# A gate network's second product on all 128 output columns, and a small product moved to another bank

### Which function is being tuned?

```python
beta = jax.nn.sigmoid(hidden_states @ W_b)                        # 1024 -> 4
...
gate_in = jnp.concatenate([hidden_states, fir_s.reshape(b, l, -1), fir_l.reshape(b, l, -1), delta_out.reshape(b, l, -1)], -1)
hid = jax.nn.gelu(gate_in @ W_fuse1 + b_fuse1, approximate=False)  # 4096 -> 2048
logits = (hid @ W_fuse2 + b_fuse2).reshape(b, l, H, 4)             # 2048 -> 16
```

### What does the change do?

The buffer `w2b` gets 112 more columns, set to zero once at the start. `pe_f2` now takes 128 columns of `w2b` from column `m * 16` on as its stationary operand and writes all 128 rows of X0; rows 0 to 15 are the same sums as before and are still the only ones read. Beta of the next tile is made in bank Y0, and from the second pass of the loop on (where a gate stage exists) its product stands in the gate stage, between `pe_f2` 14 and `pe_f2` 15. The order on ScalarE stays: gelu 15, `logf`, then beta.

```diff
-    nwrep, w2b, wbb = keep("nwrep", 256, BF16), keep("w2b", 256, BF16), keep("wbb", 32, BF16)
+    nwrep, w2b, wbb = keep("nwrep", 256, BF16), keep("w2b", 256 + 112, BF16), keep("wbb", 32, BF16)
...
-        e.dma_start(w2b[:, :], w_f2[:, :]).then_inc(*s["constg"].mark(0))
+        e.dma_start(w2b[:, 0:256], w_f2[:, :]).then_inc(*s["constg"].mark(0))
...
+        e.memset(w2b[:, 256:368], 0.0)
...
-        bank_free(w, "X0")
+        bank_free(w, "Y0")
         for c in range(NC):
             for k in range(8):
-                i = e.matmul(ps["X0"][:, c * 4:c * 4 + 4], h[:, k * 512 + c * 128:k * 512 + c * 128 + 128],
+                i = e.matmul(ps["Y0"][:, c * 4:c * 4 + 4], h[:, k * 512 + c * 128:k * 512 + c * 128 + 128],
                              wbb[:, k * 4:k * 4 + 4], start=(k == 0), stop=(k == 7))
-        i.then_inc(*s["fullX0"].mark("beta", t))
+        i.then_inc(*s["fullY0"].mark("beta", t))
...
     def act_beta(e, w, t):
-        w.wait_ge(*s["fullX0"].at("beta", t))
-        e.activation(bfr[:, :], ps["X0"][:, 0:16], AF.Tanh, bias=0.0, scale=0.5).then_inc(*s["freeX0"].mark())
+        w.wait_ge(*s["fullY0"].at("beta", t))
+        e.activation(bfr[:, :], ps["Y0"][:, 0:16], AF.Tanh, bias=0.0, scale=0.5).then_inc(*s["freeY0"].mark())
...
-        i = e.matmul(ps["X0"][0:16, :], w2b[:, m * 16:m * 16 + 16], hid[:, (m % 2) * 512:(m % 2) * 512 + 512],
+        i = e.matmul(ps["X0"][:, :], w2b[:, m * 16:m * 16 + 128], hid[:, (m % 2) * 512:(m % 2) * 512 + 512],
                      start=(m == 0), stop=(m == 15))
...
             if m:
                 pe_f2(e, w, it, m - 1)
+        if it + 1 < NT:
+            pe_beta(e, w, it + 1)
         pe_f2(e, w, it, 15)
...
             if front:
-                pe_beta(e, w, t)
+                if not back:
+                    pe_beta(e, w, t)
                 pe_proj(e, w, t, 0, VS, back)
```

### What does the profiler show before the change?

One profiled execution on the slowest core, in us unless ns is written; L12 is line 12 of the kernel. 1 busy time (PEld: TensorE's weight loads), 2 busy tenths in 40 slices (PEclk: granted clock), 3 DMA queues, 4 the chain that ended last, 5 costly groups with the idle time before them and its releaser, 6 DMA issues.

```text
span 3998.6 us, 62740 instructions; the slowest of 8 cores (3963.1 to 3998.6 us)
## 1 busy us (share of the span) xinstructions
PE 3551.3 (89%) x20791; PEld 1775.3 (44%) x20791; DVE 1815.7 (45%) x3829; ACT 1656.5 (41%) x3060; POOL 372.4 (9%) x562
## 2 busy tenths in 40 slices
PE   1066799999999999999999999999999999999789
PEld 0023434554455444554455444544455444544334
DVE  5524416661275406661275406661275406661343
ACT  3444436551365316551365316551365316551222
POOL 0101001100010002000010002000020002000100
PEclk9997799999999999999999999999999999999899
DMA  7899694865431463234531463234531463135213
GB/s 232 241 234 163 184 269 129 156 143 179 149 110 49 123 220 110 75 87 179 158 102 50 130 211 113 73 88 176 158 101 54 137 202 122 63 91 183 74 64 106
DMA packets 257295, 548.53 MB, mean 137 GB/s; under 512 B 172313, under 2 KB 172475, under 8 KB 224922
## 3 DMA queue, kind: packets, MB, share of 16 engines
q0 software_dynamic: 65888, 357.41, 30.5%
q1 hardware_dynamic: 189946, 170.33, 14.7%
q10 hardware_dynamic: 1152, 16.78, 1.5%
HBM read 502.84 MB, written 59.51 MB: 141 GB/s over the span
## 4 chain that ended last, share of the span: by engine, by line
PE 65%; DVE 11%; DMA 7%; DVEq 6%; issue 5%; ACT 4%; ACTq 2%; SPq 0%; POOL 0%; POOLq 0%
PE psD L1336 21%; PE psD L1549 13%; PE psD L830 7%; PE psD L1712 5%; PE psD L851 3%; PE psX L1728 3%; PE psY L1728 3%; DVE z L1597 2%; DMA s_cv<-dgb 1%; DMA dqb<-w_d 1%; DMA wsl<-w_g 1%; PE psX L1309 1%; PE psY L245 1%; PE psX L245 1%; DMA s_wq<-ring 1%
## 5 line engine op out<-in xcount | busy, mean ns | idle before, releaser
L1549 PE MATMUL psD<-ringq,yqf 128*128 128x512 fp8e4 x4096 | 997.7, 381 | 30.6 <-ACT tslc L1575 20.7
L1549 PEld LDWEIGHTS psD<-ringq,yqf 128*128 128x128 bf16 x4096 | 383.1, 98 | 391.7 <-issue 64.7
L1336 PE MATMUL psD<-ff,ring 128*128 128x512 bf16 x2048 | 468.3, 382 | 0.0
L830 PE MATMUL psD<-h,ring 128*128 128x512 bf16 x1536 | 376.5, 392 | 32.7 <-DMA ring<-w_v 22.0
L1346 ACT ACTIVATE hid<-psD,b1b 128x512 bf16<-128x512 f32 x128 | 87.9, 687 | 704.6 <-PE psD L1336 704.5
L1336 PEld LDWEIGHTS psD<-ff,ring 128*128 128x128 bf16 x2048 | 201.8, 99 | 245.9 <-issue 16.3
L1597 DVE SCALAR_TENSOR_TENSOR z<-psD,ystat,tslc 128x512 bf16<-128x512 f32 x256 | 191.8, 749 | 160.0 <-PE psD L1549 109.9
L1575 ACT ACTIVATE tslc<-psD,ystat 128x512 bf16<-128x512 f32 x256 | 175.6, 686 | 195.3 <-PE psD L1549 170.7
L830 PEld LDWEIGHTS psD<-h,ring 128*128 128x128 bf16 x1536 | 151.5, 100 | 225.0 <-issue 60.0
L1336 PE MATMUL psD<-h,ring 128*128 128x512 bf16 x1024 | 249.3, 387 | 1.0 <-DVE do_feat L263 1.0
L1336 PE MATMUL psD<-do_feat,ring 128*128 128x512 bf16 x1024 | 246.4, 384 | 0.0
(11 more groups left out here) (314 smaller groups left out, 5329.9 us busy)
## 6 DMA issues: line engine op xcount, KB each, us to landing
ring<-s_wf POOLq DMA_DIRECT2D x117, 1024.0 KB, 6.8
x<-x SPq DMA_DIRECT2D x16, 2048.0 KB, 12.3
ringq<-s_wg POOLq DMA_DIRECT2D x64, 512.0 KB, 3.5
ringq<-s_wu POOLq DMA_DIRECT2D x64, 512.0 KB, 3.5
ringq<-s_wd POOLq DMA_DIRECT2D x64, 512.0 KB, 4.1
ring<-s_cv POOLq DMA_DIRECT2D x48, 512.0 KB, 4.2
wsl<-w_g SPq DMA_DIRECT2D x8, 2048.0 KB, 33.2
wsl<-w_u ACTq DMA_DIRECT2D x8, 2048.0 KB, 32.4
```

The lines of the kernel that those rows point to most:

```text
L830: i = e.matmul(ps[b][:, :], sl[:, k * 512 + (m % 4) * 128:k * 512 + (m % 4) * 128 + 128], h[:, k * 512:(k + 1) * 512], start=(k == 0), sto ...
L1336: i = e.matmul(ps[b][:, :], chunk(sl, k), part(k), start=(k == 0), stop=(k == 31))
L1549: i = e.matmul(ps[b][:, :], yqf[it % 2][:, k * 512 + t2 * 128:k * 512 + t2 * 128 + 128], sl[:, k * 512:(k + 1) * 512], start=(k == 0), sto ...
```

### How long did it take before?

| | before |
|---|---|
| time, median of 3 runs | 3984.66 us (3983.9 to 4146.54) |
| time of the profiled execution | 4000.48 us |
| its span, slowest core (core 7) | 3998.6 us |
| spans of all cores | 3963.1 to 3998.6 us |
| TensorE busy | 3551.3 us (89%) |
| VectorE busy | 1815.7 us (45%) |
| ScalarE busy | 1656.5 us (41%) |
| mean granted TensorE clock, core 7 | 0.970 |
| share of the gate's first product (L1336) in the chain that ended last | 21% |

### What was expected?

TensorE was taken to bound the gate stages and mostly the later ones. About 20 us from the width and 13 us from beta, 33 us in all, nearly all let through, gave 3952 us, between 3937 and 3973 us.

### Faster or slower?

The edit saved 1.0% of the run time.

The changed kernel took 3946.03 and 3947.9 us, the kernel before 3983.9 and 3984.66 us in the runs that can be compared; the ratio is 0.990, with a 95% interval of 0.9872 to 0.9927. The medians over all four runs of each, 4023.62 against 4065.6 us, are not comparable with these numbers: the other two of each took 4099 us or more, and in those of the changed kernel the four cores of one die had a granted clock of 0.85 to 0.93, against 0.95 to 0.98 on the other die. The middle of the two comparable times fell by 37.3 us, from 3984.28 to 3946.97.

The account below looks back on a forecast made before the run.

Parts of the forecast that it names:

- TensorE sets the pace of the gate stages, and what is saved there passes through: Gate stages: TensorE busy 118.42 of 120 us; later stages mostly TensorE-bound too, so nearly all of the 33 us passes through.
- The narrow product costs 0.19 us at its two sides: Gate stage: about 0.19 us lost around each 16-column product, as if weights weren't loaded behind a running product; 128 columns restore pace.
- About 20 us from the width: Gate stages: 120 x 0.19 = 23 us saved by 128 columns, cut to about 20 us for the first tile's weight shortage.
- About 13 us from beta, 1.85 us in each of 7 tiles: Gate-stage end: beta fills the gelu wait, nothing waits for X0's copy; about 1.85 us saved in 7 tiles, 13 us.
- A lower clock by the fuller array, as the way to the other side: Gate stages, 8 x 120 us: clock 0.89 instead of 0.99 adds 107 us, giving 4059 us; no separate chance given.

### Why was the prediction right or wrong?

**The main cause of the gain is two lost stretches of TensorE in each tile.** A product with 16 stationary columns between products with 128 lost 0.204 us: a gate step took 7.326 us and now takes 7.122. With the width changed alone the kernel took 17 us less (ratio 0.9958, 0.9943 to 0.9972), and the starts in the traces give 20.0 us. The other stretch is the end of the gate stage, from the last product of the gate's first matrix to the next tile's first projection, called the end below. There beta's products no longer wait for the copy of X0 and fill the wait for gelu: 17.4 us less over seven tiles, 15.3 us of it also with beta moved alone.

**Time and range.** Predicted were 3952 us, with 3937 to 3973 us as the range, from a time before of 3984.66. The two comparable runs, 3946.03 and 3947.9 us, lie inside. The median over all four, 4023.62, lies 51 us above the range: neither the sum nor the range held a term for the granted clock of 0.85 to 0.93 that the cores of one die had in two of the four. What brings that clock is open; the kernel before had it too in two later runs (0.84 to 0.92 on one die, 4182 and 4383 us), so it does not come from the change. The forecast change was -33 us, the comparable runs show -37.3.

**TensorE sets the pace of the gate stages, and what is saved there passes through.** Held. The gate stage of tiles 1 to 7 fell from 116.16 us (beta moved alone, free of clock dips) to 113.31, and all other stages together hardly moved, 2537.6 to 2535.3 us over the eight tiles.

**The narrow product costs 0.19 us at its two sides.** Held; it was 0.204 us, step 7.326 against 7.122 us. The reason given, that the weights at either side were not loaded behind a running product, is what the loads show, but the 128 columns named with it were one answer of several. With 112 columns the kernel gained the same (ratio 0.9957), with 80 the step was 7.122 us too, and with 64 it was 7.347. So the width need not be full, only past a border between 64 and 80 columns. Products with 16 rows and 128 columns lose time at their two borders as well (0.312 us to the first of them, where 0.216 is the pace). Both fit a loss whenever the part of the array in use changes; that reason is inferred from the starts, and no trace names the part.

**About 20 us from the width.** The prediction took 15 products per tile for the gain and then cut for the first tile. With the width alone 14 save time: the 0.10 us won by the fifteenth became wait for gelu, 0.75 us in place of 0.65. And tile 0 gave nothing that stands out of the spread of the cores (a gate of 132.8 us before, 132.6 with the width alone); at its start it is short of weights (DMA share 0.99, TensorE busy 76 of 85 us). That makes 7 x 2.85 = 20.0 us; measured were 17 us with an interval of 11 to 23. The size was right, in part by luck: 14 products and not 15, and nothing from the first tile, made the term smaller, and 0.204 us in place of 0.19 made it larger.

**About 13 us from beta, 1.85 us in each of 7 tiles.** This is the term of the sum that was mis-sized. In tiles 1 to 6 the end shrank by 3.45 - 1.58 = 1.87 us, as predicted. In tile 0 it shrank by 7.77 - 1.58 = 6.2 us, and 6 x 1.87 + 6.2 = 17.4 us in all. One tile's end had been taken for all seven. In tile 0 ScalarE also has a sign step of the weight quantization in its queue, between gelu and the copy of X0, and that step waits 2.76 us for VectorE before its own 2.00 us. In the timeline of the kernel before, at the end of tile 0's gate, the copy stands behind it and beta waits for the copy:

```profile
599.22 0.69 ACT L1346 ACTIVATE hid<-psD,b1b 128x512 bf16<-128x512 f32 x1 [0.41 <-PE psD L1336]
602.67 2.00 ACT L570 ACTIVATE dqo<-dqb,epsb 128x2048 fp8e4<-128x2048 f32 x1 [2.76 <-DVE dqb L563]
604.57 0.66 ACT L1352 ACTIVATE logf<-psX,b2b 16x512 bf16<-16x512 f32 x1
...
605.38 1.00 PE L788 MATMUL psX<-wbb,h 128*128 128x4 bf16 x32 [4.92 <-ACT logf L1352]
```

The wait for the copy is 4.92 us here and 0.92 in tile 1. In the changed kernel the same sign step is still ahead of the copy, but TensorE has gone on by then; the timeline of its ScalarE at that place:

```profile
596.34 2.00 ACT L571 ACTIVATE dqo<-dqb,epsb 128x2048 fp8e4<-128x2048 f32 x1 [0.22 <-issue]
598.25 0.66 ACT L1355 ACTIVATE logf<-psX,b2b 16x512 bf16<-16x512 f32 x1
599.08 0.18 ACT L926 ACTIVATE br<-psY 128x16 f32<-128x16 f32 x1 [0.17 <-issue]
```

The projections began at 596.53 us there, ahead of the copy. The profile before had named this wait: in its list of TensorE's waits (in total, times, longest) beta's wait for the copy has 4.9 us as its longest:

```profile
PE psX L788 <- ACT logf L1352: 10.4, 7, 4.9
```

How long it is depends on when VectorE lets that sign step run. In the kernel before the end of tile 0 took 5.0 to 10.1 us on the eight cores, and with 112, 128, 80 and 64 columns and beta unmoved its median was 5.3 to 9.3 us. So the 6.2 us is the size in one pair of profiles.

**The parts.** 20.0 + 17.4 = 37.4 us, against 37.3 us between the comparable times, whose interval is 29 to 51 us. That so small a difference remains is luck: the start of tile 0's gate alone moved by 3 us between the two profiles, and the kernel before took 3984.34 to 3995.3 us from run to run in later runs.

**A lower clock by the fuller array, as the way to the other side.** Did not come. The clock of a later gate stage was 1.00 with the wide operand, and from the sixth of the page's 40 slices on, the granted clock, in tenths, is the same in the profiles before and after. The slices ahead of that, mostly the preparation of weights, differ.

### What carries over to other kernels?

Where one narrow product stands in a stream of full-width ones, look at the distances of the starts at both its sides and at when its weight load starts; if the load is held back, widen the stationary operand past half of the array (here 80 columns were enough and 64 were not) with columns whose results nobody reads, if the output rows are free; here it then cost no more than one plain product. A small product that depends on nothing recent belongs in a wait that the stream has anyway, and in a bank that no copy holds. Before multiplying what one tile shows, look at the longest wait of the group beside its mean.

### What did the runs show of the hardware?

- The step at the width is sharp: between 64 and 80 stationary columns the cost of one such product inside the stream goes from 0.225 us (7.347 - 7.122) to nothing, though the load itself gets longer. Each of the two sizes was run once, with the same step on all eight cores.
- The loss stands where full and partial products meet, for few rows as for few columns: 0.312 us instead of 0.216 to the first of four products with 16 rows, and 0.025 to 0.039 us among the four.
- A load of all 128 columns (98 ns) is shorter than one of 112 (130 ns) or 80 (117 ns). From 16 to 64 and from 80 to 112 columns, a column adds about 0.4 ns (21 / 48 and 13 / 32). The Trainium skill, "TensorE: Matmul & The Clock Gate", Weight-path perf modes — Fast Weight Load (FWL) and DoubleRow, says that the fast weight load needs the full 128 columns; the durations agree. This kernel does not feel it: the slow load of 112 columns fits behind a product of 0.216 us.
- The same page says under "The mechanism" that a load overlaps with running matmuls only when its row group differs, and also that a load into the background weight buffer is pulled ahead of running matmuls. Here all loads of the gate stage use all 128 rows, and in the changed kernel each starts about 0.21 us ahead of its product, while the one before it runs (load at 1029.04 us, product at 1029.26). So for full-width products the measurement decides against the first statement and fits the second.
